# A mixture-of-experts stage on one core: the order of ScalarE, VectorE and GpSimd over slot groups

### Which function is being tuned?

```python
xf = x.reshape(N, D)                      # N = 1024 tokens, D = 256
routing = softmax(xf @ router_w.T)        # E = 8 experts
top_w, top_i = top_k(routing, 2); top_w = top_w / sum(top_w)
combine = zeros(N, E).at[arange(N), top_i].add(top_w)
g = einsum('nd,ehd->neh', xf, w_gate)     # hidden size 512
u = einsum('nd,ehd->neh', xf, w_up)
h = silu(g) * u
y = einsum('neh,edh->ned', h, w_down)
out = x + einsum('ned,ne->nd', y, combine)
```

### Which lines change?

The order of TensorE stays. ScalarE weighs group j-2 at the head of round j, and takes tanh(j,1) and h_high(j,1) in round j and not in round j+1; VectorE follows, with the remainder of the down weights between the second gating and the second remainder of the hidden values. The remainders of the gate and up weights of groups 0 and 1 are VectorE's, those of the other groups stay with GpSimd, which adds group j-2 in round j, one earlier than before. SyncE counts the weights by expert as they land, with at most three experts on their way, and ScalarE waits for the expert that it needs and not for all. The mixer's early semaphores are cleared and freed, and `stored` is made outside.

```diff
@@ mixer, SyncE
+            sp.wait_ge(gated, 2 * CT)
+            sp.wait_ge(a_ready, 1)
+            for used in early.values():        # 24 semaphores
+                sp.sem_clear(used)
@@ experts, SyncE
-            for e in range(E):
-                for kind, name in enumerate(("w_gate", "w_up")):
-                    sp.dma_start(raw[:, e, kind, :, :], ...).then_inc(w_loaded, 16)
-                sp.dma_start(raw[:, e, 2, :, :]..., ...).then_inc(w_loaded, 16)
+            for e in range(E + 3):
+                if e >= 3:
+                    sp.wait_ge(w_loaded[e % 3], 48 * (e // 3))
+                    sp.sem_inc(in_order, 1)
+                if e < E:
+                    for kind, name in enumerate(("w_gate", "w_up")):
+                        sp.dma_start(raw[:, e, kind, :, :], ...).then_inc(w_loaded[e % 3], 16)
+                    sp.dma_start(raw[:, e, 2, :, :]..., ...).then_inc(w_loaded[e % 3], 16)
@@ experts, GpSimd
             for j in range(TILES):
-                up_low(j)
-                if j >= 3:
-                    add_tile(j - 3)
-            for j in range(TILES - 3, TILES):
+                if 2 <= j + 1 < TILES:
+                    up_low(j + 1)
+                if j >= 2:
+                    add_tile(j - 2)
+            for j in range(TILES - 2, TILES):
                 add_tile(j)
@@ experts, ScalarE
             def up_high(j):
+                if j < 3:
+                    act.wait_ge(in_order, e + 1)
+                elif j == 3:
+                    act.wait_ge(in_order, E)
...
-            act.wait_ge(w_loaded, 16 * 3 * E)
-            of = {0: up_high(0)}
-            down_high(0, of[0])
-            of[1] = up_high(1)
+            of = {0: up_high(0), 1: up_high(1)}
             x_high(0)
-            tanh_of(0, 0)
-            x_high(1)
-            h_high(0, 0)
-            down_high(1, of[1])
-            for j in range(1, TILES):
-                if j + 1 < TILES:
+            for j in range(TILES):
+                if j >= 2:
+                    weigh(j - 2, of[j - 2])
+                if 2 <= j + 1 < TILES:
                     of[j + 1] = up_high(j + 1)
-                tanh_of(j - 1, 1)
-                h_high(j - 1, 1)
                 tanh_of(j, 0)
                 if j + 1 < TILES:
                     x_high(j + 1)
+                down_high(j, of[j])
                 h_high(j, 0)
-                weigh(j - 1, of[j - 1])
-                if j + 1 < TILES:
-                    down_high(j + 1, of[j + 1])
-            tanh_of(TILES - 1, 1)
-            h_high(TILES - 1, 1)
+                tanh_of(j, 1)
+                h_high(j, 1)
+            weigh(TILES - 2, of[TILES - 2])
             weigh(TILES - 1, of[TILES - 1])
@@ experts, VectorE
-            down_low(0)
+            for j in range(2):
+                e = dve.value_load(table_at[0:1, 0, j:j + 1], min_val=0, max_val=E - 1)
+                dve.wait_ge(up_hi_done, j + 1)
+                dve.tensor_tensor(*up_parts(j, e), ALU.subtract).then_inc(first_split, 1)
             x_low(0)
-            hide(0, 0)
-            x_low(1)
-            h_low(0, 0)
-            down_low(1)
-            for j in range(1, TILES):
-                hide(j - 1, 1)
-                h_low(j - 1, 1)
+            for j in range(TILES):
                 hide(j, 0)
                 if j + 1 < TILES:
                     x_low(j + 1)
                 h_low(j, 0)
-                if j + 1 < TILES:
-                    down_low(j + 1)
-            hide(TILES - 1, 1)
-            h_low(TILES - 1, 1)
+                hide(j, 1)
+                down_low(j)
+                h_low(j, 1)
```

More of the change, by code:

```diff
@@ L808, in sb @@
             return ctx.enter_context(nc.sbuf_tensor(f"mx_{name}", shape, dt))
+        early = {}
+        EARLY = ("route_loaded", "in_loaded", "qkv_loaded", "conv_loaded", "columns_ready", "values_ready",
+                 "bias_scaled", "rw2_ready", "normed", "root_done", "gain_ready", "x1_added", "scaled", "xn_ready",
+                 "xn_transposed", "xn_T_stored", "hidden", "z_stored", "z_squared", "gelu_in", "gelu_done",
+                 "scored", "score_stored", "score_turned")
         def sem(name):
+            if name in EARLY:
+                early[name] = ctx.enter_context(nc.semaphore(f"mx_{name}"))
+                return early[name]
             return held.enter_context(nc.semaphore(f"mx_{name}"))
@@ L2036, with experts @@
 XT, YT = 6, 3
-def experts(nc, w, X1, out, ident, banks, slots, sums):
+def experts(nc, w, X1, out, ident, banks, slots, sums, stored):
     ctx = ExitStack()
@@ L2108, in experts @@
         router_loaded = sem("router_loaded")
-        w_loaded = sem("w_loaded")
+        w_loaded = [sem(f"w_loaded{i}") for i in range(3)]
+        in_order = sem("in_order")
         consts = sem("consts")
@@ L2125, in experts @@
         up_hi_done = sem("up_hi_done")
+        first_split = sem("first_split")
         up_split = sem("up_split")
@@ L2137, in experts, with up_parts, wait_for_up_split @@
         added = sem("added")
-        stored = sem("stored")
         sums_rows = sums[0:B * N1, :]
         block = ctx.enter_context(nc.Block())
+        def up_parts(j, e):
+            i = j % 2
+            return (w_lo[i][:, 0:2, :, :].rearrange("p k c n -> p (k c n)"),
+                    raw[:, bass.ds(e, 1), 0:2, :, :].rearrange("p o k c n -> p (o k c n)"),
+                    w_hi[i][:, 0:2, :, :].rearrange("p k c n -> p (k c n)").bitcast(F32))
+        def wait_for_up_split(engine, j):
+            if j < 2:
+                engine.wait_ge(first_split, j + 1)
+            else:
+                engine.wait_ge(up_split, j - 1)
         @block.sync
@@ L2146, in _ @@
             sp.dma_start(sums_rows.rearrange("(t p) d -> p t d", p=P), X1[:, :, :]).then_inc(stored, 16)
-            for e in range(E):
-                for kind, name in enumerate(("w_gate", "w_up")):
[L2149 to L2152, removed]
+            for e in range(E + 3):
[4 more added lines that the diff above has]
+                    for kind, name in enumerate(("w_gate", "w_up")):
+                        sp.dma_start(raw[:, e, kind, :, :], w[name][e].rearrange("(c p) h -> p c h", p=P)
+                                     ).then_inc(w_loaded[e % 3], 16)
+                    sp.dma_start(raw[:, e, 2, :, :].rearrange("p a n -> p (a n)").rearrange("p (c d) -> p c d", d=D),
+                                 w["w_down"][e].rearrange("(c p) d -> p c d", p=P)).then_inc(w_loaded[e % 3], 16)
             sp.wait_ge(tables_ready, 1)
@@ L2202, in up_low @@
                 pool.wait_ge(up_hi_done, j + 1)
[L2203 to L2207, removed]
+                pool.tensor_tensor(*up_parts(j, e), ALU.subtract).then_inc(up_split, 1)
             def add_tile(j):
@@ L2240, in up_high @@
                 e = act.value_load(table_at[0:1, 0, j:j + 1], min_val=0, max_val=E - 1)
+                if j < 3:
+                    act.wait_ge(in_order, e + 1)
+                elif j == 3:
+                    act.wait_ge(in_order, E)
                 if j >= 2:
                     act.wait_ge(gate_ready, 2 * (j - 1))
-                    act.wait_ge(up_split, j - 1)
+                    wait_for_up_split(act, j - 2)
                 i = j % 2
@@ L2505, in up @@
                     pe.wait_ge(x_split, j + 1)
-                    pe.wait_ge(up_split, j + 1)
+                    wait_for_up_split(pe, j)
                 if n >= 2:
@@ L2561, in program @@
         sums = nc.dram_tensor("ex_sums", (B * N1 + BIG, D), F32, kind="Internal").ap()
+        stored = ctx.enter_context(nc.semaphore("ex_stored"))
         mixer(nc, attn, X1, ident, psum, slots, ctx)
-        experts(nc, ffn, X1, out, ident, banks, slots, sums)
+        experts(nc, ffn, X1, out, ident, banks, slots, sums, stored)
 def kernel(**inputs):
```

### What did one profiled run look like?

One profiled execution on the slowest core, in us unless ns is written; L12 is line 12 of the kernel. 1 busy time (PEld: TensorE's weight loads), 2 busy tenths in 40 slices (PEclk: granted clock), 3 DMA queues, 4 the chain that ended last, 5 costly groups with the idle time before them and its releaser, 6 DMA issues. The chain is left out here.

```text
span 1768.7 us, 29515 instructions
## 1 busy us (share of the span) xinstructions
PE 1506.7 (85%) x11988; PEld 1158.1 (65%) x11988; DVE 1132.6 (64%) x1285; ACT 707.3 (40%) x954; POOL 454.6 (26%) x272
## 2 busy tenths in 40 slices
PE   5999999999998999999999999977967785377775
PEld 4777766777776777776677787654434444377775
DVE  4586487568558657658755855856779984343332
ACT  3444354334445433434433433333643322244441
POOL 4300033000004100002300000010279981545453
PEclk9999999999999999999999999997989996688887
DMA  4000020000012000002100000002173006412212
GB/s 164 13 11 10 25 81 22 2 21 11 1 50 77 1 13 10 10 13 81 34 1 13 19 2 1 1 11 70 74 230 89 1 1 237 158 25 37 37 25 48
DMA packets 62371, 76.50 MB, mean 43 GB/s; under 512 B 6368, under 2 KB 47968, under 8 KB 61840
## 3 DMA queue, kind: packets, MB, share of 16 engines
q1 hardware_dynamic: 57152, 68.51, 12.6%
q0 software_dynamic: 5088, 6.11, 2.3%
HBM read 58.39 MB, written 17.25 MB: 43 GB/s over the span
## 5 line engine op out<-in xcount | busy, mean ns | idle before, releaser
L496 DVE TENSOR_REDUCE xa_maxes<-psum 128x2 f32<-128x1024 f32 (+1 forms) x288 | 332.7, 1162 | 266.8 <-PE psum L677 266.8
L422 ACT ACTIVATE xa_probs<-psum 128x1024 f32<-128x1024 f32 x272 | 269.0, 1026 | 324.0 <-PE psum L710 311.1
L517 DVE TENSOR_TENSOR xa_prob_sum<-xa_prob_sum,xa_probs 128x1024 f32<-128x1024 f32 x240 | 309.2, 1288 | 11.2 <-ACT xa_probs L422 10.5
L722 PE MATMUL psum<-xa_probs,xa_vals 128*64 128x256 f32 x2176 | 263.1, 385 | 2.1 <-DVE xa_heads_T L531 1.6
L722 PEld LDWEIGHTS psum<-xa_probs,xa_vals 128*64 128x64 f32 x2176 | 146.5, 136 | 92.6 <-issue 23.4
L347 POOL TENSOR_TENSOR xa_w_lo<-xa_stage,xa_w_hi 128x768 fp32r<-128x768 f32 x16 | 31.9, 1994 | 615.9 <-ACT xa_w_hi L382 615.9
L609 PE MATMUL psum<-xa_wv_hi,xa_ctx_hi 128*128 128x256 f32 x512 | 148.4, 290 | 21.3 <-DVE xa_maxes L496 18.4
L704 PE MATMUL psum<-xa_q_hi,xa_k_hi 64*128 64x256 f32 x1088 | 156.5, 284 | 0.6 <-issue 0.6
L708 PE MATMUL psum<-xa_q_hi,xa_k_lo 64*128 64x256 f32 x1088 | 154.5, 280 | 0.0
L710 PE MATMUL psum<-xa_neg_max,xa_ones 64*128 64x256 f32 x1088 | 154.4, 280 | 0.0
L706 PE MATMUL psum<-xa_q_lo,xa_k_hi 64*128 64x256 f32 x1088 | 154.0, 279 | 0.0
(11 more groups left out here) (318 smaller groups left out, 3105.4 us busy)
## 6 DMA issues: line engine op xcount, KB each, us to landing
xa_ctx_in<-in_ctxT_dram SPq DMA_DIRECT2D x32, 512.0 KB, 3.7
ex_slots<-mx_blank_tile SPq DMA_DIRECT2D x2, 4372.5 KB, 36.5
xa_stage<-in_L_xattn_Wk_dram SPq DMA_DIRECT2D x32, 128.0 KB, 2.4
xa_stage<-in_L_xattn_Wv_dram SPq DMA_DIRECT2D x16, 256.0 KB, 2.9
ex_raw<-in_L_ffn_w_gate_dram SPq DMA_DIRECT2D x8, 512.0 KB, 10.8
ex_raw<-in_L_ffn_w_up_dram SPq DMA_DIRECT2D x8, 512.0 KB, 10.8
ex_raw<-in_L_ffn_w_down_dram SPq DMA_DIRECT2D x8, 512.0 KB, 11.2
ex_xt<-ex_slots SPq DMA_DIRECT2D x15, 265.0 KB, 3.0
```

Source lines behind the costliest of these rows:

```text
L422: nc.scalar.activation(probs[:, n % RING, :], S[:, 2 * (n % 2):2 * (n % 2) + 2, :].rearrange("p h q -> p (h q)"), ACT.Exp, scale=HD ** -0. ...
L496: dve.tensor_reduce(maxes[:, qt, :, g:g + 1], max_banks(v, g, qt)[:, :, 0:group_keys(g)[1]], AX_X, ALU.max).then_inc(max_reduced, 1)
L517: dve.tensor_tensor(prob_sum[:, :], prob_sum[:, :], probs[:, n % RING, :], ALU.add).then_inc(summed, 1)
L722: i = pe.matmul(O[half[h], 0:N1], vals[:, 2 * j + t, lanes:lanes + HD], probs[:, n % RING, (2 * h + t) * N1:(2 * h + t + 1) * N1], start=( ...
```

### What were the times without the change?

| what | value |
|---|---|
| time, median of 3 runs (lowest to highest) | 1774.57 us (1770.17 to 1778.8) |
| the profiled execution: time, span | 1770.43 us, 1768.7 us |
| mean granted TensorE clock | 0.945 |
| TensorE / VectorE / ScalarE / GpSimd busy | 85% / 64% / 40% / 26% of the span |
| experts' part: its first instructions, its last | 1472.9 us, 1768.7 us |
| last weights of the experts landed | 1518.5 us |
| 1600 to 1640 us: TensorE / VectorE / ScalarE / GpSimd busy | 28.3 / 17.6 / 16.9 / 23.3 of 40 us |
| 1600 to 1640 us: granted TensorE clock | 0.83 |

### What did the forecast say?

A loop bounds the experts' part: ScalarE's weighing after the down product delays the second tanh TensorE awaits. Rounds 68 us, start 6 and tail 2 give 76 us less: 1774.6 to 1698 us, range 1684 to 1728 us.

### Did it help?

Change in run time: -5.0%.

| | before | changed |
|---|---|---|
| time, median (lowest to highest) | 1772.72 us (1770.17 to 1778.8), 4 runs | 1685.51 us (1682.53 to 1688.34), 4 runs |
| span of the profiled execution | 1768.7 us | 1680.8 us |
| mean granted TensorE clock | 0.945 | 0.963 |

The ratio is 0.9503, 95% interval 0.947 to 0.9536: the changed kernel is about 87 us, or 5%, faster. The work is the same, with 11,988 matmuls in both.

The account below looks back on a forecast made before the run.

Parts of the forecast that it names:

- the new round: Experts' rounds after the change: 9.8 us each instead of some 14.5 us, so 210.2 us become 142 us, 68 us less.
- second loop: Beside TensorE's 9.1 us a round: weighing 0.84, expert's number and up weights' rounding about 3, GpSimd 4.65, with handovers 8.8 us.
- The start: Before the first gate and up matmul: TensorE's 7.39 us idle for the first rows' remainder falls to about 1.5, 6 us less.
- the early count of weights: At the experts' start: rows arrive no earlier, so counting weights early brings only the 6 us of the earlier split.
- The end: The tail of the experts' part: gains some 2 us.
- The ways to the other side: Ways to a slower result: TensorE's lower clock, about 1810 us, or likelier misses at VectorE or GpSimd, 1714 us; slower 0.03.
- TensorE at the lower level throughout: In the rounds: matmuls at up to twice the distance, 18 us a round, about 1810 us; held unlikely, no separate chance given.
- GpSimd's round: In the rounds: GpSimd's 4.65 us and two additions pass TensorE's round, 11 us a round, 1714 us; a more likely miss.
- VectorE's subtraction of the down weights: In the rounds: VectorE's weight subtraction collides with GpSimd's, 11 us a round, 1714 us; a more likely miss, no chance given.

### Why was the prediction right, and what in it was off?

**The main cause.** The forecast of 1698 us, 76 us less, held in direction and range; the kernel took 1685.51 us, 87 us less. It lies only 1.5 us above the lower end of the range of 1684 to 1728 us, and two of its four runs lie below that end, so the range held narrowly. Nearly all of the gain is the new order of ScalarE with VectorE behind it. With this order alone, the start being as before (all weights awaited, the first two remainders on GpSimd), the kernel took 1684.42 us; with the new start alone and the old order, 1771.49 us. In the old order ScalarE weighed a group once its down product had ended, rounded the next down and up weights, and only then took the second tanh, whose result TensorE's second half of the next round waited for. TensorE stood still up to 3.9 us a round, 51.9 us in all, and its clock fell. In the new order it works without a gap from 1540 to 1660 us, at a granted clock of 1.00 against 0.83 to 0.87. The rounds, from the first gate and up matmul to the last, fell from 210.2 to 130.8 us. In one round of the old kernel, whose weighing began at 1627.18 us, the rounding of the down weights, that of the up weights and the second tanh follow one another:

```profile
1627.91 1.06 ACT L2255 ACTIVATE ex_w_hi<-ex_raw 128x1024 fp32r x1
1628.86 1.91 ACT L2245 ACTIVATE ex_w_hi<-ex_raw 128x2048 fp32r x1
1630.66 0.59 ACT L2272 ACTIVATE ex_tanh<-psum 128x512 f32<-128x512 f32 x1
```

With the weighing alone put back ahead of the second tanh, the kernel took 1719.57 us, 34 us more than the changed one, with gaps of 1.5 to 2.0 us and the granted clock still at 1.00. The old gap was longer by the two roundings, as the rows have it: from the weighing to TensorE's second half 7.01 us passed in the old kernel, and 4.74 us with the weighing alone put back.

**The wait and the clock.** The prediction took a round from 14.5 us to one in which all matmuls stand 0.118 us apart, and so had both in its sum without telling them apart. With the old wait kept but filled with 31 unused matmuls a round, the rounds took 187.7 us. So of the 79.4 us that the rounds gained, about 22.5 are the clock and 56.9 the wait. In the old kernel matmuls behind a gap stood 0.21 us apart, as the first line shows against the next, and 0.12 us once the clock had risen:

```profile
1620.85 0.41 PE L2517 MATMUL psum<-ex_x_lo,ex_w_hi 128*128 128x256 f32 x1
...
1621.07 0.41 PE L2518 MATMUL psum<-ex_x_hi,ex_w_lo 128*128 128x256 f32 x1
...
1622.74 0.28 PE L2517 MATMUL psum<-ex_x_lo,ex_w_hi 128*128 128x256 f32 x1
1622.86 0.28 PE L2518 MATMUL psum<-ex_x_hi,ex_w_lo 128*128 128x256 f32 x1
```

**The term that was mis-sized: the new round.** The prediction said 9.8 us, from 9.1 us of TensorE's own work and 0.7 us more for a second loop over ScalarE and GpSimd that it put at 8.8 us, and so 142 us for the rounds. The trace has 8.95 us, all of it TensorE's own work, and 130.8 us. That is 11 us of the 12.5 us between the forecast and the measured time. The second loop is shorter: from the weighing to the start of GpSimd's remainder it takes 2.93 us (1590.44 to 1593.37), where 3.8 us had been summed (0.84 for the weighing, and about 3 for reading the expert's number and rounding the up weights). The 3 us were a misreading of the old round: of the time from the weighing's end (1628.02) to GpSimd's start (1630.94), 0.84 us belong to the rounding of the down weights, the first of the three lines further up, and the new order takes that rounding out of this loop. In the changed kernel the rounding of the up weights, 1.92 us, follows the weighing directly, so that reading the expert's number adds nothing that shows. GpSimd is ready 1.0 us before TensorE needs it, so TensorE alone sets the round, and nothing is to be added for handovers to a path that has slack.

**The start.** Six us less was forecast, and 6.3 us were measured by the part's own length, but the reason was only half right. The prediction gave it to the weights being split while the scatter runs. With the old start under the new order, the first gate and up matmul came after 53.5 us against 53.1 us: the order, which takes the down weights' remainder from ahead of the first rows' remainder, is enough by itself. With the old order and the new start it came after 55.2 us, against 59.4 us before. Counted from the moment when TensorE begins to turn the first rows, which leaves out when they happen to arrive, it was 8.48 us before, 2.87 us with the new order alone, 2.50 us with the new start alone and 2.50 us with both. Each of the two removes the same collision (the subtraction of the down weights, 9.27 us long beside GpSimd, ahead of the first rows' remainder), and together they bring it once. The step that the early count of weights brings nothing more, since the rows arrive no earlier, held.

**The end.** Some 2 us were forecast, 3.5 us measured (26.3 to 22.8 us from the last gate and up matmul). The last down product no longer waits for a second tanh behind a weighing; with the weighing put back, the end took 26.4 us again. What remains there is GpSimd's additions into DRAM, each pair waiting for the one before it to land, as the chain of waits of the changed kernel shows (start, length in us, what):

```profile
1653.76 3.72 DMA ex_sums<-X,ex_xt
1657.48 0.27 issue
1657.74 1.55 POOL ex_sums L2247
1659.29 0.30 issue
1659.59 3.83 DMA ex_sums<-X,ex_xt
```

**The ways to the other side.** TensorE at the lower level throughout did not come: the granted clock was 1.00 from 1540 to 1660 us. Its price, about 1810 us, was also loosely summed: 18 us for 9.8 us in the forecast's own sum of the rounds, with the 8 us of start and end, gives 1805 us, and about 1820 us when the first and last groups are doubled too. GpSimd's round did not pass TensorE's: a remainder of 4.73 us and two additions of 1.56 us fit in 8.95 us. VectorE's subtraction of the down weights, two operands in the same memory that GpSimd reads, had taken 9.27 us beside GpSimd once before; now all 15 took at most 1.33 us, as the line shows. Twelve of them start within 0.6 us after a remainder of GpSimd has ended, one (1.33 us) begins 0.24 us before such an end, and the first and the last have none near:

```profile
L2450 DVE TENSOR_TENSOR ex_w_lo<-ex_raw,ex_w_hi x15: 1224/1226/1327, 1537.7 to 1660.8; 128x1024 fp32r<-128x1024 f32 x15
```

### What carries over to other kernels?

Where one in-order engine serves several stages of a pipeline, write its program in the order in which the bottleneck engine produces and needs things: one operation that waits for the end of a round, put ahead of one that the next half-round needs, cost 1.5 to 2.0 us in each of 13 rounds here, and 3.8 to 3.9 us in 12 rounds where two roundings stood behind it. When a wait on TensorE goes, look at the granted clock behind it too; filling the wait with unused matmuls measures that share by itself (about 22.5 of 79.4 us). Two remedies for one collision do not add up, so time each alone before both are kept.

### What did the runs show of the hardware?

Gaps of 1.5 to 2.0 us, one in each of 13 rounds, left the granted clock at 1.00 (the kernel with the weighing put back, 1540 to 1660 us), while gaps of 3.8 to 3.9 us in 12 rounds brought it to 0.83 to 0.87 (the kernel before). That kernel has two gaps of another length, the first of 1.72 us and the last of 3.30 us. The stretches of 3.20 us right behind them have a granted clock of 1.00 and 0.55:

```profile
1546.49:1549.69 3.20, 3.20 (x27) 3.20 (x28) 2.52 (x4) 0.80 (x2) 1.52 (x1) 1.00 0.02 5
1738.40:1741.60 3.20, 3.20 (x16) 3.20 (x17) 1.93 (x3) 0.60 (x1) 0.00 (x0) 0.55 0.21 35
```

No run has gaps between 2.0 and 3.3 us in its rounds.

VectorE's subtraction with both operands in SBUF delayed GpSimd's issue of an indirect DMA here. In the changed kernel the scatters took 0.96 us each (the first 1.23 us), but 2.30 and 1.90 us beside VectorE's two remainders. In the kernel with the new order alone, where VectorE makes no such remainders, all 16 took 0.96 us but for the first with 1.23 us:

```profile
1500.45 0.96 POOL L2231 DMA_INDIRECT ex_slots<-ex_xr,ex_slot_at  x1 [0.31 <-issue]
1500.89 4.49 DVE L2480 TENSOR_TENSOR ex_w_lo<-ex_raw,ex_w_hi 128x2048 fp32r<-128x2048 f32 x2 [3.08 <-ACT ex_w_hi L2280]
1501.72 2.30 POOL L2231 DMA_INDIRECT ex_slots<-ex_xr,ex_slot_at  x1 [0.30 <-issue]
...
1504.32 1.90 POOL L2231 DMA_INDIRECT ex_slots<-ex_xr,ex_slot_at  x1 [0.30 <-issue]
```

The Trainium skill, "GPSIMD Engine Reference", section "Specifications", says that GpSimd shares its SBUF interfaces with VectorE and names instructions with two SBUF inputs among those that contend. The 9.27 us of the old kernel's subtraction beside two of GpSimd, against 1.23 us elsewhere, agree with that.
